# Vision cross-attention by groups of four blocks, with the projection of h as split products

## The diff under test

The 64 units are walked by groups of four blocks: for each group, over quads, and within a quad over its four blocks. The projection of one head is made for the 512 tokens of a group at once. For it h and `fold_qk` are each cut into a high and a low part of type float32r, and three products (high high, high low, low high) over two halves of the contraction are summed in one bank. The scale is folded into `fold_qk`, so the negated maximum comes straight from the reduction. The context of a group is loaded at once, in two slots, the first two ahead of all constants and weights. The folds use eight banks instead of two. `prob` has four slots, `probT` and `oT` one. y of a group's four blocks is kept in two banks. The transposition stands two units behind the scores, weighing and y three. The normalised block is written straight to `h_kept_rows`, from which TensorE transposes it; the copy on GpSimd is gone. Loops are unrolled.

The core of the new side:

```diff
+            UNITS = NB * NQ
+            NQK = KD * H * CD
+            qk_parts = nc.alloc_sbuf_tensor_at("fold_qk_parts", [P, 2 * NQK], F32R, offset=work_at + 4 * H * D)
+            fq_hi, fq_lo = (qk_parts[:, at:at + NQK].rearrange("p (k h c) -> p k h c", k=KD, h=H) for at in (0, NQK))
+            w(2 * NQK)
+            ctxT = w(2 * QUAD * P, "p (s b t) -> p s b t", s=2, b=QUAD)
+            ctx_sb = w(2 * QUAD * CD, "p (s b c) -> p s b c", s=2, b=QUAD)
+            nmx, z, rz = (w(4 * QUAD, "p (s h) -> p s h", s=4) for _ in range(3))
+            assert H * D + 2 * NQK + 16 * P + NB + 12 * QUAD <= kept_at
+            w = carver(arena[0])
+            qT = w(2 * QUAD * T4, "p (s h t) -> p s h t", s=2, h=QUAD)
+            NHP = 2 * KD * T4
+            hp = nc.alloc_sbuf_tensor_at("h5_parts", [P, NHP], F32R, offset=odd_at + 4 * 2 * QUAD * T4)[:, :].rearrange("p (c k t) -> p c k t", c=2, k=KD)
+            w(NHP)
+            prob = w(4 * T4, "p (s h t) -> p s h t", s=4, h=QUAD)
+            probT = w(T4, "p (h t) -> p h t", h=QUAD)
+            oT = w(T4, "p (h t) -> p h t", h=QUAD)
+            mask = w(NB * P // 2).bitcast(BF16).rearrange("p (b t) -> p b t", b=NB)
+            w = carver(work[:, kept_at:])
+            mask_u8 = w(NB * P // 4).bitcast(U8)
+            mask_f = w(NB * P, "p (b t) -> p b t", b=NB)
+            b_fold, b_proj, b_S, b_pT, b_oT, b_y, b_h = bank, bank[0:2], 2, 3, 4, bank[5:7], bank[7]
+            f32 = lambda v: v.bitcast(F32)
+            folded, fold_hi, fold_lo = sem("folded"), sem("fold_high"), sem("fold_low")
+            ctx_in = [sem(f"ctx_in{g}") for g in range(NG)]
+            mask_in, setup = sem("mask_in"), sem("setup")
+            h_hi, h_lo, pj, pj_sb = sem("h_high"), sem("h_low"), sem("proj"), sem("proj_sb")
+            S_ps, S_masked, S_neg, S_exp = sem("S"), sem("S_masked"), sem("S_neg"), sem("S_exp")
...
+            def block_of(u):
+                return u // 16 * QUAD + u % QUAD
+            def steps(body):
+                for i in range(UNITS + 8):
+                    body(i, lambda delay: 0 <= i - delay < UNITS)
+            def ended(i):
+                g, left = divmod(i - 17, 16)
+                return QUAD * g + left if 0 <= g < NG and left < 4 else None
+                def load_ctx(g):
+                    sync.dma_start(ctxT[:, g % 2], A["ctxT"][QUAD * g:QUAD * g + QUAD].rearrange("b c t -> c b t")).then_inc(ctx_in[g], 16)
+                    sync.dma_start(ctx_sb[:, g % 2], A["ctx"][QUAD * g:QUAD * g + QUAD].rearrange("b t c -> t b c")).then_inc(ctx_in[g], 16)
+                load_ctx(0)
+                load_ctx(1)
+                for g in range(2, NG):
+                    sync.wait_ge(o_ps, 16 * (g - 1))
+                    load_ctx(g)
...
+                    if f >= 8:
+                        pe.wait_ge(fold_hi, f - 7)
+                        wait_past(pe, fold_lo, f - 7 - H)
+                    ps, g = b_fold[f % 8], h // (H // KVH)
+                pe.wait_ge(fold_lo, H)
+                def project(p):
+                    pe.wait_ge(h_lo, p // 16 + 1)
+                    wait_past(pe, pj_sb, p - 1)
+                    terms = [(wt, part, k) for wt, part in ((fq_hi, 0), (fq_hi, 1), (fq_lo, 0)) for k in range(KD)]
+                    for j, (wt, part, k) in enumerate(terms):
+                        m = nc.tensor.matmul(b_proj[p % 2][:, :], wt[:, k, p % 16, :], hp[:, part, k, :], start=(j == 0), stop=(j == len(terms) - 1))
+                    m.then_inc(pj, 1)
+                def scores(u):
+                    g, b = u // 16, u % QUAD
+                    pe.wait_ge(ctx_in[g], 32)
+                    wait_past(pe, S_masked, u)
+                    pe.wait_ge(pj_sb, 4 * (u // 4) + 4)
+                        m = nc.tensor.matmul(bank[b_S][:, h * P:h * P + P], qT[:, u // 4 % 2, h, b * P:b * P + P], ctxT[:, g % 2, b, :],
+                                             start=True, stop=True)
+                    m.then_inc(S_ps, 1)
+                def transpose_p(u):
+                    wait_past(pe, pT_sb, u)
+                    pe.wait_ge(p_norm, u + 1)
+                        t = nc.tensor.transpose(bank[b_pT][:, h * P:h * P + P], prob[:, u % 4, h, :], ident[:, :])
+                    t.then_inc(pT_ps, 1)
+                def weigh(u):
+                    wait_past(pe, o_sb, u)
+                    pe.wait_ge(pT_sb, u + 1)
+                    nc.tensor.matmul(bank[b_oT][:, :], ctx_sb[:, u // 16 % 2, u % QUAD, :], probT, start=True, stop=True).then_inc(o_ps, 1)
+                def project_y(u):
+                    g, q, b = u // 16, u // 4 % 4, u % QUAD
+                    opens = q == 0 and b % 2 == 0
+                    closes = q == NQ - 1 and b % 2 == 1
+                    if opens:
+                        wait_past(pe, s.x_new, QUAD * (g - 1) + b + 2)
+                    pe.wait_ge(o_sb, u + 1)
+                        m = nc.tensor.matmul(b_y[b // 2][:, b % 2 * D:b % 2 * D + D], oT[:, h, :], fold[:, QUAD * q + h, :],
+                                             start=(opens and h == 0), stop=(closes and h == QUAD - 1), skip_group_check=True)
+                def transpose_h(n):
+                    pe.wait_ge(s.h, n + 1)
+                    wait_past(pe, s.hT, n)
+                    for k in range(KD):
+                        t = nc.tensor.transpose(b_h[:, k * P:k * P + P], h_kept_rows[:, n, k * P:k * P + P], ident[:, :])
+                    t.then_inc(s.tp, 1)
+                for p in range(QUAD):
+                    project(p)
+                    if on(3):
+                        weigh(i - 3)
+                    if on(0):
+                        scores(i)
+                    if on(2):
+                        transpose_p(i - 2)
+                    n = ended(i - 2)
+                    if n is not None:
+                        transpose_h(n)
+                    if on(-4):
+                        project(i + 4)
+                    if on(3):
+                        project_y(i - 3)
+                steps(body)
...
+                    src = b_fold[f % 8][:, 0:D].rearrange("p (k c) -> p k c", k=KD)
+                    if kind == "vo":
+                        nc.scalar.activation(fold[:, h, :].rearrange("p (k c) -> p k c", k=KD), src, ACT.Copy).then_inc(fold_hi, 1)
+                    else:
+                        nc.scalar.activation(fq_hi[:, :, h, :], src, ACT.Copy, scale=scale).then_inc(fold_hi, 1)
+                def high_h(g):
+                    wait_past(act, pj, 16 * g)
+                    nc.scalar.activation(hp[:, 0], hT[:, :, g * T4:(g + 1) * T4], ACT.Copy).then_inc(h_hi, 1)
+                def copy_proj(p):
+                    wait_past(act, S_ps, 4 * (p // 4 - 1))
+                    act.wait_ge(pj, p + 1)
+                    nc.scalar.activation(qT[:, p // 4 % 2, p % 4, :], b_proj[p % 2][:, :], ACT.Copy).then_inc(pj_sb, 1)
+                def exps(u):
+                    wait_past(act, z_inv, u - 3)
+                    act.wait_ge(S_neg, u + 1)
+                        a = nc.scalar.activation(prob[:, u % 4, h, :], prob[:, u % 4, h, :], ACT.Exp, bias=nmx[:, u % 4, h:h + 1],
+                                                 accum_out=z[:, u % 4, h:h + 1])
+                def copy_oT(u):
+                    wait_past(act, o_used, u)
+                    act.wait_ge(o_ps, u + 1)
+                    nc.scalar.activation(oT, bank_q[b_oT], ACT.Copy).then_inc(o_sb, 1)
+                act.wait_ge(folded, len(fold_ops))
+                high_h(0)
+                for p in range(QUAD):
+                    copy_proj(p)
+                    if i % 16 == 12 and i // 16 + 1 < NG:
+                        high_h(i // 16 + 1)
+                    if on(3):
+                        copy_oT(i - 3)
+                    n = ended(i - 3)
+                    if n is not None:
+                        norm_store(act, s, n, b_h)
+                    if on(0):
+                        exps(i)
+                    if on(-4):
+                        copy_proj(i + 4)
+                steps(body)
...
+                nc.vector.tensor_reduce(any_on, mask_f, AX_X, ALU.max).then_inc(setup, 1)
+                nc.vector.tensor_scalar(mask_f, mask_f, -1.0, BIG, ALU.add, ALU.mult).then_inc(setup, 1)
+                for h in range(H):
+                    dve.wait_ge(fold_hi, H + h + 1)
+                    nc.vector.scalar_tensor_tensor(out=fq_lo[:, :, h, :], in0=b_fold[(H + h) % 8][:, 0:D].rearrange("p (k c) -> p k c", k=KD),
+                                                   scalar=scale, in1=f32(fq_hi[:, :, h, :]), op0=ALU.mult, op1=ALU.subtract).then_inc(fold_lo, 1)
+                def low_h(g):
+                    dve.wait_ge(h_hi, g + 1)
+                    nc.vector.tensor_tensor(hp[:, 1], hT[:, :, g * T4:(g + 1) * T4], f32(hp[:, 0]), ALU.subtract).then_inc(h_lo, 1)
+                low_h(0)
```

(153 more changed lines are left out.)

22 lines of the change are left out of this document (removed).

## What the kernel has to compute

```python
# T_text = T_vis = 128, N_HEADS = 16, N_KV_HEADS = 8, HEAD_DIM = 128, D_TEXT = 256, D_VISION = 128
q = (text_hidden @ Wq).reshape(B, T_text, N_HEADS, HEAD_DIM).transpose(0, 2, 1, 3)
k = (vision_tokens @ Wk).reshape(B, T_vis, N_KV_HEADS, HEAD_DIM).transpose(0, 2, 1, 3)
v = (vision_tokens @ Wv).reshape(B, T_vis, N_KV_HEADS, HEAD_DIM).transpose(0, 2, 1, 3)
k = jnp.repeat(k, GROUPS, axis=1)
v = jnp.repeat(v, GROUPS, axis=1)
scores = jnp.einsum('bhtd,bhsd->bhts', q, k) / scale
scores = jnp.where(mask, scores, -jnp.inf)
attn = jax.nn.softmax(scores, axis=-1)
attn = jnp.nan_to_num(attn, nan=0.0)
out = jnp.einsum('bhts,bhsd->bhtd', attn, v)
return out.transpose(0, 2, 1, 3).reshape(B, T_text, N_HEADS * HEAD_DIM) @ Wo
```

## Where the time went without the edit

| | |
|---|---|
| median of 3 runs | 1625.27 us (1624.49 to 1626.12) |
| profiled execution | 1619.2 us, span 1617.4 us |
| TensorE busy | 1433.8 us, 89% of the span |
| VectorE, ScalarE, GpSimd busy | 1027.2, 749.5, 617.7 us |
| TensorE busy from 1080 to 1400 us | 320 of 320 us, granted clock 1.00 |
| TensorE busy from 1000 to 1040 us | 13.29 of 40 us, granted clock 0.66 |

### Its profile

One profiled execution on the slowest core, in us unless ns is written; L12 is line 12 of the kernel. 1 busy time (PEld: TensorE's weight loads), 2 busy tenths in 40 slices (PEclk: granted clock), 3 DMA queues, 4 the chain that ended last, 5 costly groups with the idle time before them and its releaser, 6 DMA issues. The chain is left out here.

```text
span 1617.4 us, 28968 instructions
## 1 busy us (share of the span) xinstructions
PE 1433.8 (89%) x8134; PEld 1144.0 (71%) x8134; DVE 1027.2 (64%) x3467; ACT 749.5 (46%) x2166; POOL 617.7 (38%) x608
## 2 busy tenths in 40 slices
PE   4887999999999997996999997399999999986693
PEld 2564777777777776785777775388888888775582
DVE  4796687887878776685777772145554555454254
ACT  3343566566665665563555543145455444411230
POOL 3342566666666662453333320022222221206353
PEclk9999999999999999998999997699999999978797
DMA  7002000000000001003000005500000000002455
GB/s 257 1 0 82 4 6 4 6 4 5 5 5 5 3 5 35 0 1 131 2 0 0 0 0 145 203 8 5 5 6 5 6 5 6 3 1 82 133 162 201
DMA packets 55817, 62.19 MB, mean 38 GB/s; under 512 B 4944, under 2 KB 51152, under 8 KB 55248
## 3 DMA queue, kind: packets, MB, share of 16 engines
q1 hardware_dynamic: 51920, 50.95, 9.6%
q0 software_dynamic: 3840, 10.56, 1.8%
HBM read 48.84 MB, written 19.04 MB: 42 GB/s over the span
## 5 line engine op out<-in xcount | busy, mean ns | idle before, releaser
L1882 POOL TENSOR_TENSOR work<-work 128x512 f32<-128x512 f32 x64 | 66.5, 1039 | 347.9 <-DVE work L1846 347.9
L1790 ACT ACTIVATE work<-work 128x128 f32<-128x128 f32 x256 | 99.6, 390 | 174.8 <-DVE work L1838 174.8
L911 DVE CUSTOM_DVE_ANT_0 work<-work 128x128 f32<-128x128 f32 x512 | 133.3, 315 | 58.7 <-ACT work L854 46.8
L1826 DVE TENSOR_TENSOR work<-bank,work 128x512 f32<-128x512 f32 x64 | 44.3, 692 | 151.3 <-PE bank L1733 151.3
L872 ACT ACTIVATE work<-bank,work 128x128 f32<-128x128 f32 x256 | 113.7, 454 | 53.9 <-DVE work L951 53.9
L1723 PE MATMUL bank<-hT,work 128*128 (+1 forms) x1024 | 126.1, 277 | 0.5 <-ACT work L1778 0.5
L1756 PE MATMUL bank<-work 128*128 128x256 f32 x512 | 122.3, 382 | 1.5 <-ACT work L1797 1.5
L820 PE MATMUL bank<-work 128*128 128x256 f32 x512 | 121.2, 380 | 0.7 <-ACT work L879 0.7
L1723 PEld LDWEIGHTS bank<-hT,work 128*128 128x128 f32 x1024 | 120.7, 194 | 0.7 <-ACT work L1778 0.7
L779 PE MATMUL bank<-ident,work 128*128 128x128 f32 x768 | 106.0, 274 | 10.2 <-POOL work L1053 6.5
L773 PE MATMUL bank<-wq_high_and_h 128*128 128x512 f32 x256 | 106.0, 495 | 0.0
(11 more groups left out here) (281 smaller groups left out, 3581.5 us busy)
## 6 DMA issues: line engine op xcount, KB each, us to landing
h_rows<-in_pad_rows SPq DMA_DIRECT2D x1, 6240.0 KB, 24.6
work<-h_rows SPq DMA_DIRECT2D x12, 520.0 KB, 3.8
x_resid<-in_x SPq DMA_DIRECT2D x4, 512.0 KB, 5.6
arena_even<-in_L_xattn_Wq SPq DMA_DIRECT2D x1, 2048.0 KB, 11.6
arena_even<-in_L_xattn_Wo SPq DMA_DIRECT2D x1, 2048.0 KB, 19.6
work<-in_ctxT SPq DMA_DIRECT2D x32, 64.0 KB, 1.8
work<-in_ctx SPq DMA_DIRECT2D x32, 64.0 KB, 1.8
arena_odd<-in_L_ffn_w_gate_up SPq DMA_DIRECT2D x1, 2048.0 KB, 8.4
```

Of the source, the lines that this page charges most:

```text
L911: t = nc.vector.tensor_tensor_reduce(junk[:, h, :], v, v, 1.0, 0.0, ALU.mult, ALU.add, ssq[:, QUAD * q + h:QUAD * q + h + 1])
L1790: a = nc.scalar.activation(prob[:, q % 2, h, :], prob[:, q % 2, h, :], ACT.Exp, bias=nmx[:, g:g + 1], scale=scale, accum_out=z[:, g:g + 1])
```

## Expected

The prediction took the stage to be bound by TensorE. From 1625.3 us it took 25 for the wait and 19 for the projection, added 5 of costs and took 4 for early projections: 1582 us, range 1562 to 1606.

## On the chip

Faster: a run takes 3.7% less time than it did.

| | before | after |
|---|---|---|
| median, this comparison | 1625.21 us (4 runs) | 1564.70 us (1562.61 to 1566.60, 4 runs) |
| profiled span | 1617.4 us | 1561.1 us |
| TensorE busy | 1433.8 us (89%) | 1398.2 us (90%) |
| VectorE, ScalarE, GpSimd busy | 1027.2, 749.5, 617.7 us | 1022.9, 746.8, 612.2 us |

The kernel is faster: ratio 0.9627, 95% interval 0.961 to 0.9644, or 60.5 us by the medians. The spans of the two profiled executions are 56.3 us apart (the profiled execution of before was one of its shorter ones).

What follows compares the result with a forecast made beforehand.

Steps and rivals of the forecast that it cites:

- the two main mechanisms: Stage 5 on TensorE: no wait of the first scores for the context, about 25 us; cheaper projections, 19 us after losses.
- the losses that I counted: A quarter of the projection's 25 us gain, leaving 19 us, and 5 us for split h and the last blocks' normalisation.
- my 0.3 each: Projection's gain per unit in the loop: 0.4 us less, times 64 about 25 us, counted as 19 us.
- projections made ahead of the loop: Before the loop of stage 5: projections already made there take 4 us off the sum.
- The wait at the start: Start of stage 5: context goes ahead of the next stage's weights, first scores near 1011 us, about 25 us gained.
- The split projection: Projections in the loop: 24 products of 512 columns per four units, 1.41 us a unit, 0.4 us less, about 25 us.
- the quarter that I took off: Loop of units: a quarter of the projection's 25 us gain counted as lost to the chain, leaving 19 us.
- the chain of 4.3 us: Scores, mask, maximum, exponentials, projection copy: about 4.3 us, close to the 4.4 us TensorE has in between.
- The costs, 5 us: Split h for new groups, three times about 1 us; last four blocks normalised one behind the other, 2 to 3 us.
- The way to the other side: Single probT and oT, copy behind exponentials: units held 0.8 us, 51 us added, near 1633 us; chance of slower 0.04.

## Looking back

### Why the prediction was right, and where its terms were off

I forecast 1582 us, with a range of 1562 to 1606, and a kernel that is faster; 1564.7 us was measured. The direction and the two main mechanisms held. The size did not: 43 us were forecast and 60.5 came, from a third mechanism that I had not seen and from terms that were too small or too dear. That the time still lies in the range, 2.7 us above its lower end, is owed to the width of the range and not to the sum: without any of the losses that I counted the sum would still be 1571 us. The gain comes from three places, shown by putting each back alone in the changed kernel: context loads behind the weights again cost 27 us (1591.8 us), a float32 projection instead of the split one 16 us (1580.7 us), TensorE's old order within a step 17 us (1581.6 us). All three put back gave 1625.0 us, the time of before. Each of the three costs is known to some 3 us.

The two traces say where the sum went off. Up to the first scores the stage gained 23.9 us (25 forecast). The next 57 units gained 27.5 us, 0.48 each, where my 0.3 each make 17: 22 of them are transposition and projection, 5 mainly the scores. The last six units took 24.5 us instead of 33.9, 9.4 less, where I had 4 for projections made ahead of the loop. Against this, the way from the last weigh to the next stage took 2.3 us more, and the stages around this one 1.8.

**The wait at the start, 25 us: held.** TensorE waited 26.1 us for the first context, whose transfer stood in the queue behind the weights of the next stage and the padding rows. I named the weights as the cause; the trace shows that most of the wait stands behind the padding rows, one transfer of 6240 KB: the last weights landed at about 1016.9 us, the padding rows at 1035.6. No run tells the two apart. Counted from the start of the stage, the first scores came 23.9 us earlier. The folds took 16.3 us instead of 20.9, as forecast.
**The split projection: the saving of 0.4 us a unit held, its parts less so.** I had priced the projection at 1.41 us instead of about 1.8. It took 1.47 instead of 1.78, and the transposition ahead of it became 0.08 us shorter, so that the two together fell from 2.22 to 1.83 us a unit. Float32 products of 512 columns in its place took 2.15 us with the transposition, so 0.32 of the 0.39 us is the type and 0.07 comes with the grouping. The step that failed is the quarter that I took off, 6 us: I held that the chain of 4.3 us from scores to the copied projection would bind against the 4.4 us that TensorE has in between. It did not. TensorE's waits in the steady part of the loop (1060 to 1340 us) sum to 1.4 us in the changed kernel, 1.2 of them for the split h.

**TensorE's order within a step: missed; put back, it costs 17 us of the 60.** My sum has no term for it. I read the diff for what each engine does and not for where y stands among TensorE's work. Before, the copy of the projection ended at 1205.48 us and the scores started at 1205.54: TensorE counted as 100% busy and yet paid 0.98 us for scores that take 0.89 where two transpositions of h stood in between. In the changed kernel y stands between the projection and the next weighing, so that the copy of the projection ends ahead of the scores (at 1187.52 us for scores at 1187.96), and transposition and projection stand between scores and y, so that the copy of oT is done as well. Projecting four heads ahead doesn't do it alone, since every fourth unit's scores need the projection of the step before. With y directly behind the scores again, y took 1.83 us instead of 1.72 in two units of three, weighing and scores 0.22 us more in the fourth, the mean unit 5.54 us instead of 5.39, 8.6 us over 57 units. Each of the last units, without a projection, took 5.22 us instead of 4.32; there the copy of the transposed probabilities lay open. The changed kernel has seven weighings behind its last projection and the kernel before three, so the old order costs more at its end than it cost before: the 17 us are what the order is worth in the changed kernel. The Trainium skill, "TensorE: Matmul & The Clock Gate", section "Step-by-step: what each phase is for", says that TensorE pulls weight loads ahead of matmuls in flight, while the matmuls stay in order. The trace fits that: the loads vanish from the path wherever their operand is ready early, and about 0.1 us of one shows where it is ready only at the start of its matmul.

**The costs, 5 us: somewhat too high.** The wait of a new group for its split h was 1.2 us for all three groups, not 3 us. The last blocks, normalised one behind the other, cost the 2 to 3 us that I had given them: from the last weigh to the next stage 10.1 us passed, where the kernel before took 7.9 us.

**The way to the other side, 1633 us: did not come.** It had each unit held 0.8 us by the single buffers of probT and oT and by the copy behind the exponentials. With those buffers single, the unit fell by 0.48 us, and TensorE waited 0.2 us in all for the copy of the transposed probabilities between 1060 and 1340 us.

### What to carry to other kernels

When an engine counts as 100% busy, look at the distance between starts of the same group with different neighbours: 0.98 against 0.89 us showed a copy that ended too late. No wait of TensorE's matmuls in the steady part did; the row of its weight loads did, with 27.6 us of waiting for that copy:

```profile
L1733 PEld LDWEIGHTS bank<-work 128*128 128x128 f32 x512 | 62.8, 193 | 59.6 <-ACT work L1783 27.6
```

In a software pipeline try the longest piece of work that doesn't depend on the last transposition behind it, so that the copy out of the bank runs under it; here it was worth 0.15 us a unit in the loop and 0.9 us a unit at its end, where nothing is left to project. And look at what stands ahead of a stage's first operand in a queue of transfers, and how large it is: moving a few small loads ahead of the next stage's weights and padding rows was worth more than the better product (27 us against 16), provided that enough blocks go ahead. In the kernel before, with the context of one block alone moved ahead, 7.9 us came back as a wait at the next.

### What the runs showed of the hardware that was not expected

At a granted clock of 1.00, float32r products of 512 columns with a new load of weights each stood 0.23 to 0.25 us apart; a float32 product of the same size took 0.86 us. Three of the first against one of the second is 0.69 to 0.74 us against 0.86, so here splitting a float32 product in three paid 14 to 20%, before the cost of the splitting.

After a wait of 8 to 27 us the first group of scores took 2.08 us instead of 1.13 and the next group about 3 us. In the kernel before, behind its wait of 26.1 us, the granted clock was 0.52 from 1035 to 1040.5 us, about the lower of the two levels (1.2 of 2.4 GHz), and 1.00 from 1040.5 to 1060 us. At the end of the loop, where TensorE waited 0.94 and 0.75 us a unit, the same showed in the changed kernel with TensorE's old order (y in 3.62 us instead of 1.99, granted clock 0.76 from 1366 to 1380 us) and not in the one with the context and the float32 projection put back too, which had the same waits and kept 1.00. So what the old order costs at the end differed by some 3 us between these two executions; why is not shown.
